# A graph-network and mixture-of-experts kernel: the experts' first layer with its units on partitions

## The chip, the cores and the metric

The kernel runs on one core of a Trainium2 chip. The metric is the device time of one execution in microseconds (us). Three executions of the kernel before took 544.52, 545.09 and 546.75 us; the median is 545.09 us.

## The reference

256 nodes with 512 features pass through four blocks, each added to its input: a graph convolution, a small table operation on the features, a message-passing layer over 8192 edges, and at last a mixture of experts. The change touches the last one only:

```python
# x: [256, 512] (layer-normalised: "tok"), 64 experts, hidden width 64 each
probs = softmax(x @ Wg + bg)                      # [256, 64]
topk_vals, topk_idx = top_k(probs, 2)
sparse_w = sum(one_hot(topk_idx, 64) * topk_vals[..., None], axis=-2)   # the gates
h = relu(einsum('bsd,edh->bseh', x, W1) + b1)     # first layer, all experts
expert_out = einsum('bseh,ehd->bsed', h, W2) + b2 # second layer
out = einsum('bse,bsed->bsd', sparse_w, expert_out) + x
out = layernorm(out) * gamma + beta
```

All 64 experts are computed for all tokens, and the gate (zero for all but two experts) multiplies the hidden units before the second layer. So the two layers are two dense products, 512 to 4096 and 4096 to 512.

## The kernel before

The program is written engine by engine: each engine has its own list of instructions in order, and waits on semaphores. A step f (0 to 7) of the experts' stage covers eight experts, which are 512 hidden units. Every float32 product is made of three products of rounded parts, called hi and lo: hi by hi, hi by lo, lo by hi. ScalarE makes the hi part with a copy, VectorE the lo part with a subtraction.

What each engine does in a step before:

- **TensorE** (`hidden`, L1122): tokens are the stationary operand and 512 units stream past, two chunks of 128 tokens with 12 matmuls of 512 columns each. The result has tokens on partitions, in PSUM `pb` or `pa` by the parity of f. Then `gated_transposes` (by way of L774): eight transposes of 128x128 turn the gated hidden units, so that units lie on partitions, into `pc`. Then `expert_out` (L1146): 24 matmuls of 512 columns, accumulating in `pg` over all steps. The order on the engine is transposes of f, hidden of f+2, expert_out of f.
- **VectorE**: adds the bias row (L1646) and does ReLU and gate in one operation (L1651), each twice per step; makes `gT_lo` (L1657), `fw1_lo` (L1506) and `fw2_lo` (L1510).
- **ScalarE**: makes `gT_hi` (L751), `fw1_hi` (L692) and `fw2_hi` (L701).
- **SyncE** issues the loads of 1 MB of first-layer weights (L365), 1 MB of second-layer weights (L368) and a bias row spread to all partitions (256 KB, L364) per step, into buffers of two.
- **GpSimd** gathers edge rows by indirect DMAs (L447) in the message-passing layer, which ends near 340 us. In the experts' stage it has only small powers (L467).

Ahead of the steps lie the logits (L1110), softmax and top 2 on VectorE and ScalarE (L1612 to L1635), hidden of step 0, two transposes of the gates (L774), hidden of step 1, and the product of the gates with the second-layer bias (L1165), in this order on TensorE. ScalarE copies the transposed gates to `gatesT` (L744) after it has made `fw1_hi` of step 2. The VectorE does the hidden units of step 0 right after the gates, and then `fw2_lo` of step 0, an addition to `x3` (L1673) and `fw1_lo` of step 2.

Elsewhere the message-passing layer already computes an update with weights stationary and 256 nodes streaming (L1079, 48 matmuls of 256 columns with the same three products).

Of the kernel before, what the change touches and what calls it, by code (L numbers as in the profile page):

```python
# [14 lines left out]
P = 128  # L15
# [5 lines left out]
def gnn_ffn_stack(nc, x, src, dst, edge_attr, w0, b0, w1, b1, w2, b2, w3, b3, w4, b4, gamma1, beta1,  # L21
# [14 lines left out]
    FS = EX * EH // HC  # L36
    assert (NC, DC, P % EA, NS % 2) == (2, 4, 0, 0)

    xs_rows = nc.dram_tensor("xs_rows", [N, D], F32)
    xd_rows = nc.dram_tensor("xd_rows", [N, D], F32)  # L40

    with ExitStack() as ctx:
# [160 lines left out]
        fb1_rows = sb("fb1_rows", [P, EX * EH], F32)  # L203
        fb2_sb = sb("fb2_sb", [EX, D], F32)
        g_sb = sb("g_sb", [P, NC, HC], F32)
# [3 lines left out]
        fw1_hi = sb("fw1_hi", [P, 2, XS, DC, EH], F32R)  # L209
        fw1_lo = sb("fw1_lo", [P, 2, XS, DC, EH], F32R)  # L210
# [39 lines left out]
        def l2_banks(s, half):  # L250
# [8 lines left out]
        ld_fb1 = (sem("ld_fb1_even"), sem("ld_fb1_odd"))  # L259
# [42 lines left out]
        logits_ps, neg_max, exp_sum, gates_ready, gatesT_ps, gatesT_ready, f1_sum = map(sem, (  # L302
            "logits_ps", "neg_max", "exp_sum", "gates_ready", "gatesT_ps", "gatesT_ready", "f1_sum"))
        f1_ps, f1_g, gT_ps, gT_ready, f2_ps, f2_chunk, fin_ready, stored = map(sem, (
            "f1_ps", "f1_g", "gT_ps", "gT_ready", "f2_ps", "f2_chunk", "fin_ready", "stored"))
# [8 lines left out]
        def _(sp):  # L314
# [46 lines left out]
            fb1_row = fb1.rearrange("e h -> (e h)")  # L361
# [32 lines left out]
        def _(pool):  # L394
# [70 lines left out]
            for n, (which, c) in enumerate((which, c) for which in (3, 4, 0) for c in range(NC)):  # L465
                pool.wait_ge(chunk_var, n + 1)
                pool.tensor_tensor(rstd[:, which, c:c + 1], var_eps[:, which, c:c + 1], minus_half[:, 0:1], ALU.pow).then_inc(chunk_rstd, 1)  # L467


        @block.scalar  # L470
        def _(act):
# [215 lines left out]
            def fw1_high(f, parity, first=False):  # L687
                act.wait_ge(ld_fw1[parity], 8 * (f - parity) + 16)
                if not first:

                    act.wait_ge(f1_ps, f - 1)
                act.activation(fw1_hi[:, parity], fw1_raw[:, parity], ACT.Copy).then_inc(fw1_hi_ready, 1)  # L692
# [53 lines left out]
            def gated_high(f, first=False, used=None, dest=gT_hi, source=pc):  # L746
                act.wait_ge(gT_ps, f + 1)
                if not first:

                    act.wait_ge(f2_ps, used or f)  # L750
                act.activation(dest[:, :, :], source.rearrange("p b (k n) -> p (b k) n", n=N), ACT.Copy).then_inc(gT_hi_ready, 1)  # L751

            def step(f, parity, fw1_more=True, fw2_more=True, first=False):
                gated_high(f, first)
                if fw1_more:
                    fw1_high(f + 3, 1 - parity)
                if fw2_more:
                    fw2_high(f + 1, 1 - parity, first)

            step(0, 0, first=True)  # L760
            with act.Fori(0, (FS - 4) // 2) as i:
                step(2 * i + 1, 1)
                step(2 * i + 2, 0)
            step(FS - 3, 1, fw1_more=False)

            gated_high(FS - 2, first=True, dest=gT2_hi, source=pb)
            fw2_high(FS - 1, 1)
            gated_high(FS - 1, used=FS - 2)


        @block.tensor
        def _(pe):
# [333 lines left out]
            pe.wait_ge(ld_wg, 32)  # L1106
# [7 lines left out]
            def hidden(f, parity):  # L1114

                pe.wait_ge(fw1_lo_ready, f + 1)
                dest = (pb, pa)[parity]
                for n in range(NC):
                    at = slice(n * P, (n + 1) * P)
                    for k in range(DC):  # L1120
                        for a, b in ((tokT_hi, fw1_hi), (tokT_hi, fw1_lo), (tokT_lo, fw1_hi)):
                            last = pe.matmul(dest[:, n, :], a[:, k, at], b[:, parity, :, k, :],  # L1122
                                             start=k == 0 and a is tokT_hi and b is fw1_hi, stop=k == DC - 1 and a is tokT_lo)
                last.then_inc(f1_ps, 1)

            def gated_transposes(f, first=False, dest=pc, left=None):

                pe.wait_ge(f1_g, 2 * f + 2)
                if not first:
                    pe.wait_ge(gT_ready, left or f)  # L1130
                view = dest.rearrange("p b (k n) -> p (b k) n", n=N)
                for n in range(NC):
                    for k in range(HC // P):
                        last = transposed(view[:, k, n * P:(n + 1) * P], g_sb[:, n, k * P:(k + 1) * P], P)
                last.then_inc(gT_ps, 1)

            def expert_out(f, parity, final=False, parts=(gT_hi, gT_lo)):

                pe.wait_ge(gT_ready, f + 1)
                pe.wait_ge(fw2_lo_ready, f + 1)  # L1140
                for n in range(NC):
                    at = slice(n * P, (n + 1) * P)
                    hi, lo = parts
                    for k in range(HC // P):
                        for a, b in ((hi, fw2_hi), (hi, fw2_lo), (lo, fw2_hi)):
                            last = pe.matmul(pg[:, n, :], a[:, k, at], b[:, parity, k, :],  # L1146
                                             start=False, stop=final and k == HC // P - 1 and a is lo)
                    if final:
                        last.then_inc(f2_chunk, 1)
                if not final:  # L1150
# [3 lines left out]
            hidden(0, 0)  # L1154
            pe.wait_ge(gates_ready, 1)
            for n in range(NC):
                last = transposed(pc[0:EX, 0, n * P:(n + 1) * P], gates[:, n, :], P)
            last.then_inc(gatesT_ps, 1)

            pe.wait_ge(neg_max, 1)  # L1160
            hidden(1, 1)
# [4 lines left out]

            def step(f, parity, more=True, first=False, final=False):
                gated_transposes(f, first)
                if more:
                    hidden(f + 2, parity)  # L1170
                expert_out(f, parity, final)

            step(0, 0, first=True)
            with pe.Fori(0, (FS - 4) // 2) as i:
                step(2 * i + 1, 1)
                step(2 * i + 2, 0)

            gated_transposes(FS - 3)
            hidden(FS - 1, 1)
            gated_transposes(FS - 2, first=True, dest=pb)  # L1180
            expert_out(FS - 3, 1)
            gated_transposes(FS - 1, left=FS - 2)
            expert_out(FS - 2, 0, parts=(gT2_hi, gT2_lo))
            expert_out(FS - 1, 1, final=True)


        @block.vector
        def _(dve):
# [315 lines left out]
            def fw1_low(f, parity):  # L1504
                dve.wait_ge(fw1_hi_ready, f + 1)
                dve.tensor_tensor(fw1_lo[:, parity], fw1_raw[:, parity], fw1_hi[:, parity].bitcast(F32), ALU.subtract).then_inc(fw1_lo_ready, 1)  # L1506
# [103 lines left out]
            dve.wait_ge(logits_ps, 1)  # L1610
            for c in range(NC):
# [27 lines left out]
            def gated(f, parity, first=False):  # L1639
                dve.wait_ge(f1_ps, f + 1)  # L1640
                dve.wait_ge(ld_fb1[parity], 8 * (f - parity) + 16)
                if not first:

                    dve.wait_ge(gT_ps, f)
                for c in range(NC):
                    dve.tensor_tensor(g_sb[:, c, :], (pb, pa)[parity][:, c, :], fb1_rows[:, bass.ts(f, HC)], ALU.add).then_inc(f1_sum, 1)  # L1646
                for c in range(NC):
                    dve.wait_ge(f1_sum, 2 * f + c + 1)
                    gate = gates[:, c, bass.ts(f, XS)].unsqueeze(2).broadcast_to((P, XS, EH))
                    by_expert = g_sb[:, c, :].rearrange("p (e h) -> p e h", h=EH)  # L1650
                    dve.scalar_tensor_tensor(out=by_expert, in0=by_expert, scalar=0.0, in1=gate,  # L1651
                                             op0=ALU.max, op1=ALU.mult).then_inc(f1_g, 1)

            def gated_low(f, parts=(gT_hi, gT_lo), source=pc):
                hi, lo = parts
                dve.wait_ge(gT_hi_ready, f + 1)
                dve.tensor_tensor(lo[:, :, :], source.rearrange("p b (k n) -> p (b k) n", n=N), hi[:, :, :].bitcast(F32),  # L1657
                                  ALU.subtract).then_inc(gT_ready, 1)

            def step(f, parity, fw1_more=True, fw2_more=True, last=False):  # L1660
# [54 lines left out]
```

## Time and profile before

| | |
|---|---|
| median of three executions | 545.09 us |
| the profiled execution | 544.7 us |
| its span, first to last instruction | 542.8 us |
| granted TensorE clock over the span | 0.996 |
| TensorE busy | 511.9 us, 94% |
| VectorE busy | 444.8 us, 82% |
| ScalarE busy | 382.2 us, 70% |
| GpSimd busy | 173.9 us, 32% |

The span leaves out 1.9 us of the execution. Busy time of TensorE is not a measure of its load, since matmuls overlap; the distance from one start to the next is. The experts' stage is the last 105 us of the span.

### The profile page before, as it was taken

Reading aid. Unit: us, or ns where it says so; the run is one execution under the profiler, and the core shown is the slowest. Engines: PE = TensorE matmul, PEld = TensorE weight load, DVE = VectorE, ACT = ScalarE, POOL = GpSimd, SP = SyncE. Lnnn points to the kernel's source line nnn. Section 1 sums busy time; section 2 is a strip of 40 time slices with the busy share of each in tenths; the row PEclk is TensorE's granted clock in tenths of the full one; section 3 lists DMA queues with packets and bytes.
Section 4 is the critical chain, followed back from the end, with each engine's and each line's share of the span. In section 5 each row is a group of like instructions: output and inputs, shape, how many; then the busy total and the mean of one; then the engine's idle time right before and its main releaser. Section 6 shows DMA issues by size and latency. Waiting matters only on the chain.

```text
span 542.8 us, 7268 instructions
## 1 busy us (share of the span) xinstructions
PE 511.9 (94%) x2609; PEld 419.6 (77%) x2609; DVE 444.8 (82%) x706; ACT 382.2 (70%) x407; POOL 173.9 (32%) x148
## 2 busy tenths in 40 slices
PE   4989887989999999999999999999898989999995
PEld 2756766878888888888888888888776777888884
DVE  7977547897988988898898898898877988755775
ACT  1478547798998998989989989999885533334420
POOL 2023377654265456446447437000000100000001
PEclk9999999999999999999999999999999999999998
DMA  8940165542252242343243244107009835566201
GB/s 233 292 101 2 39 182 174 161 143 82 74 156 74 86 149 77 97 135 96 83 130 107 86 116 120 37 1 251 1 0 262 283 98 174 176 181 217 104 2 39
DMA packets 38703, 65.42 MB, mean 121 GB/s; under 512 B 11348, under 2 KB 19800, under 8 KB 38680
## 3 DMA queue, kind: packets, MB, share of 16 engines
q1 hardware_dynamic: 29080, 33.66, 20.3%
q0 software_dynamic: 9600, 31.46, 19.6%
q8 instruction: 13, 0.21, 0.2%
q14 instruction: 10, 0.08, 0.1%
HBM read 63.54 MB, written 1.57 MB: 120 GB/s over the span
## 4 chain that ended last, share of the span: by engine, by line
PE 78%; DVE 12%; ACT 7%; issue 2%; DMA 0%; POOL 0%; DVEq 0%; SPq 0%
PE pc L960 27%; PE pg L972 9%; PE pg L1146 8%; PE pb L941 5%; PE pa L941 4%; PE pa L1122 4%; PE pb L1122 3%; PE pb L927 2%; PE pa L927 2%; PE pa L824 2%; PE pc L774 1%; PE pa L904 1%; DVE t L1376 1%; PE pb L1023 1%; PE pg L960 1%
## 5 line engine op out<-in xcount | busy, mean ns | idle before, releaser
L447 POOL DMA_INDIRECT edge_rows<-xs_rows,idx_rows x60 | 86.3, 1439 | 109.1 <-PE pa L941 86.4
L960 PE MATMUL pc<-w_hi,h_hi 128*128 128x512 f32 x232 | 91.8, 396 | 2.8 <-DVE pre L1410 1.5
L960 PE MATMUL pc<-w_hi,h_lo 128*128 128x512 f32 x232 | 90.4, 389 | 0.0
L960 PE MATMUL pc<-w_lo,h_hi 128*128 128x512 f32 x232 | 90.3, 389 | 0.0
L580 ACT ACTIVATE t<-t 128x1024 f32<-128x1024 f32 x62 | 65.6, 1058 | 13.8 <-DVE t L1370 12.8
L447 POOL DMA_INDIRECT edge_rows<-xd_rows,idx_rows x60 | 66.2, 1103 | 18.3 <-issue 18.0
L467 POOL TENSOR_TENSOR rstd<-var_eps,minus_half 128x1 f32<-128x1 f32 x6 | 4.9, 810 | 194.8 <-DVE var_eps L1577 194.8
L582 ACT ACTIVATE t<-t 128x1024 f32<-128x1024 f32 x62 | 65.8, 1062 | 2.0
L960 PEld LDWEIGHTS pc<-w_hi,h_hi 128*128 128x128 f32 x232 | 43.6, 188 | 11.8 <-issue 3.4
L960 PEld LDWEIGHTS pc<-w_hi,h_lo 128*128 128x128 f32 x232 | 43.5, 188 | 9.2
L960 PEld LDWEIGHTS pc<-w_lo,h_hi 128*128 128x128 f32 x232 | 43.6, 188 | 8.5
L1376 DVE SCALAR_TENSOR_TENSOR t<-t,pre 128x1024 f32<-128x1024 f32 x30 | 36.5, 1218 | 14.7 <-ACT t L582 14.7
L1366 DVE TENSOR_SCALAR t<-t 128x1024 f32<-128x1024 f32 x62 | 43.9, 708 | 4.5 <-ACT t L557 4.3
L972 PE MATMUL pg<-m_lo,ohd 128*128 128x512 f32 x120 | 46.7, 389 | 0.0
L972 PE MATMUL pg<-m_hi,ohd 128*128 128x512 f32 x120 | 46.7, 389 | 0.0
L1410 DVE TENSOR_TENSOR pre<-pc,b_rows 128x512 f32<-128x512 f32 x58 | 37.2, 682 | 7.9 <-PE pc L960 7.9
L1401 DVE TENSOR_TENSOR m_lo<-t,m_hi 128x1024 fp32r<-128x1024 f32 x30 | 36.7, 1223 | 6.5 <-ACT m_hi L596 6.5
L1370 DVE SCALAR_TENSOR_TENSOR t<-t 128x1024 f32<-128x1024 f32 x32 | 39.2, 1225 | 1.1
L569 ACT ACTIVATE t<-pre 128x1024 f32<-128x1024 f32 x30 | 31.6, 1052 | 11.1 <-DVE pre L1410 11.1
L1396 DVE TENSOR_TENSOR h_lo<-t,h_hi 128x1024 fp32r<-128x1024 f32 x32 | 37.7, 1216 | 1.1 <-ACT h_hi L589 1.1
L751 ACT ACTIVATE gT_hi<-pc 128x1024 fp32r<-128x1024 f32 x7 | 7.2, 1025 | 43.1 <-PE pc L774 43.1
L596 ACT ACTIVATE m_hi<-t 128x1024 fp32r<-128x1024 f32 x30 | 31.8, 1061 | 6.9 <-DVE t L1376 6.1
(336 smaller groups left out, 1197.3 us busy)
## 6 DMA issues: line engine op xcount, KB each, us to landing
fw_raw<-in_L_ffn_W_dram SPq DMA_DIRECT2D x16, 1024.0 KB, 7.5
w_sb<-in_L_gnn_W_dram SPq DMA_DIRECT2D x2, 2048.0 KB, 10.3
fb_rows<-in_L_ffn_b_dram SPq DMA_DIRECT2D x8, 256.0 KB, 5.9
ea_raw<-in_edge_attr_dram SPq DMA_DIRECT2D x8, 128.0 KB, 5.3
w_sb<-in_L_gnn_weight_dram SPq DMA_DIRECT2D x1, 1024.0 KB, 7.1
w_raw<-in_L_gnn_W_dram SPq DMA_DIRECT2D x1, 1024.0 KB, 7.8
w_sb<-in_L_gnn_W_dram SPq DMA_DIRECT2D x1, 1024.0 KB, 11.6
edge_rows<-xs_rows,idx_rows POOLq DMA_INDIRECT x60, 3.9
```

The source lines that it names most:

```text
L447: pool.indirect_dma_start(edge_rows[:, s % 2, which, t, :], None, (xs_rows, xd_rows)[which][:, :], bass.IndirectOffsetOnAxis(idx_rows[:, w ...
L580: act.activation(t[:, half], t[:, half], ACT.Ln, bias=1.0 if square_here else 2.0).then_inc(layer["ln"], 1)
L582: act.activation(t[:, half], t[:, half], ACT.Exp, scale=-1.0).then_inc(layer["r"], 1)
L941: last = pe.matmul(dest[:, t * P:(t + 1) * P], edge_rows[:, parity, which, t, cols], ident[:, :], start=False, stop=which == 1 and t == TP ...
L960: last = pe.matmul(dest[:, j, :], a[:, parity, k, at], b[:, k, :], start=n == 0, stop=n == 3 * DC - 1)
L972: last = pe.matmul(pg[:, n, :], ohd[:, parity, 2 * half + j, n * P:(n + 1) * P], part[:, half, j, :], start=first and half == 0 and j == 0 ...
L1122: last = pe.matmul(dest[:, n, :], a[:, k, at], b[:, parity, :, k, :], start=k == 0 and a is tokT_hi and b is fw1_hi, stop=k == DC - 1 and ...
L1146: last = pe.matmul(pg[:, n, :], a[:, k, at], b[:, parity, k, :], start=False, stop=final and k == HC // P - 1 and a is lo)
L1366: dve.tensor_scalar(t[:, half], t[:, half], EXP_CAP, None, ALU.min).then_inc(layer["cap"], 1)
L1370: dve.scalar_tensor_tensor(out=t[:, half], in0=t[:, half], scalar=2.0, in1=t[:, half], op0=ALU.add, op1=ALU.mult).then_inc(layer["square"], 1)
L1376: dve.scalar_tensor_tensor(out=t[:, half], in0=t[:, half], scalar=0.5, in1=pre, op0=ALU.subtract, op1=ALU.mult).then_inc(layer["y"], 1)
L1396: dve.tensor_tensor(h_lo[:, parity, 2 * half:2 * half + 2, :], t1[:, half], h_hi[:, parity, 2 * half:2 * half + 2, :].bitcast(F32), ALU.su ...
```

## The change

The first layer is turned round. A block of 128 units (two experts) becomes the stationary operand, and all 256 tokens stream past, so the hidden units come out with units on partitions. A step has 48 matmuls of 256 columns for 24 of 512. The transposes of each step go. Bias and ReLU become one ScalarE activation per block of 128 units, with the bias as a column. The gates must now lie on the same partitions as their units: the transposed gates are written to DRAM by a DMA from GpSimd and read back, each expert's row repeated to 64 partitions, two DMAs of 256 KB per step from GpSimd, two buffers. The loops are written out. PSUM for the first layer takes three buffers (`pb`, `pa`, `pc`), and TensorE's order becomes expert_out of f, hidden of f+3. The bias rows of the steps are replaced by one load of 16 KB, one transpose and one copy.

```diff
-            def load_fw(f, parity):
-                sp.dma_start(fb1_rows[:, bass.ts(f, HC)], rows(fb1_row[bass.ts(f, HC)], HC)).then_inc(ld_fb1[parity], 16)
+            sp.dma_start(fb1_nat[:, :], fb1.rearrange("e h -> (e h)").rearrange("(c p) -> c p", p=P)).then_inc(ld_wg, 16)
...
+            def load_gates(f):     # GpSimd
+                if f >= GS:        # GS = 2 buffers
+                    pool.wait_ge(f1_g, f - GS + 1)
+                of_step = gate_rows[f * XS:(f + 1) * XS, :].rearrange("(b h) n -> h b n", h=2)
+                for half in range(2):
+                    pool.dma_start(gate_of[half * EH:(half + 1) * EH, f % GS, :, :],
+                                   of_step[half].unsqueeze(0).broadcast_to((EH, HB, N))).then_inc(ld_gate[f % GS], 16)
+            pool.wait_ge(gatesT_ready, 1)
+            pool.dma_start(gate_rows[:, :], gatesT[:, :]).then_inc(gates_stored, 16)
+            pool.wait_ge(gates_stored, 16)
+            for f in range(FS):
+                load_gates(f)
...
-            fw1_high(2, 0)
             act.wait_ge(gatesT_ps, 1)
             act.activation(gatesT[:, :], pc[0:EX, 0, 0:N], ACT.Copy).then_inc(gatesT_ready, 1)
+            fw1_high(2, 0)
+            def rectified(f):      # ScalarE
+                act.wait_ge(f1_ps, f + 1)
+                if f >= 2:
+                    act.wait_ge(gT_ready, f - 1)
+                for b in range(HB):
+                    last = act.activation(g_sb[:, f % 2, b, :], blocks(hidden_ps(f))[:, b, :], ACT.Relu, bias=fb1_cols[:, f * HB + b:f * HB + b + 1])
+                last.then_inc(f1_relu, 1)
+            rectified(0)
+            for f in range(FS):
+                if f + 1 < FS:
+                    rectified(f + 1)
+                gated_high(f)
+                if f + 1 < FS:
+                    fw2_high(f + 1, (f + 1) % 2, f == 0)
+                if f + 3 < FS:
+                    fw1_high(f + 3, (f + 3) % 2)
...
+            def hidden(f):         # TensorE
+                pe.wait_ge(fw1_lo_ready, f + 1)
+                if f >= 3:
+                    pe.wait_ge(f1_relu, f - 2)
+                dest = blocks(hidden_ps(f))
+                for b in range(HB):
+                    if f == 1 and b == 1:
+                        pe.wait_ge(gates_ready, 1)
+                        for n in range(NC):
+                            last = transposed(pc[0:EX, 0, n * P:(n + 1) * P], gates[:, n, :], P)
+                        last.then_inc(gatesT_ps, 1)
+                    at = slice(b * P, (b + 1) * P)
+                    for k in range(DC):
+                        for a, t in ((fw1_hi, tokT_hi), (fw1_lo, tokT_hi), (fw1_hi, tokT_lo)):
+                            last = pe.matmul(dest[:, b, :], a[:, f % 2, k, at], t[:, k, :], ...)
+                last.then_inc(f1_ps, 1)
...
-            gated_transposes(f, first); hidden(f + 2, parity); expert_out(f, parity)
+            hidden(0); hidden(1); (gates by bias); hidden(2)
+            for f in range(FS):
+                expert_out(f)
+                if f + 3 < FS:
+                    hidden(f + 3)
...
+            def gated(f):          # VectorE
+                dve.wait_ge(f1_relu, f + 1)
+                dve.wait_ge(ld_gate[f % GS], 32 * (f // GS) + 32)
+                dve.tensor_tensor(g_sb[:, f % 2], g_sb[:, f % 2], gate_of[:, f % GS], ALU.mult).then_inc(f1_g, 1)
+            def gated_low(f):
+                hi, lo = gT[f % 2]
+                dve.wait_ge(gT_hi_ready, f + 1)
+                dve.tensor_tensor(lo[:, :, :], g_sb[:, f % 2], hi[:, :, :].bitcast(F32), ALU.subtract).then_inc(gT_ready, 1)
+            fw1_low(2, 0)
+            fw2_low(0, 0)
+            for c in range(NC):
+                dve.tensor_tensor(x3[:, c, :], x3[:, c, :], beta2_rows[:, :], ALU.add)
+            gated(0)
+            for f in range(FS):
+                gated_low(f)
+                if f + 1 < FS:
+                    gated(f + 1)
+                    fw2_low(f + 1, (f + 1) % 2)
+                if f + 3 < FS:
+                    fw1_low(f + 3, (f + 3) % 2)
```

Not shown: `fw1_hi` and `fw1_lo` are now laid out by k with the 512 units of a step in a row, so their copies write in runs of 64 elements; the last powers of GpSimd (for the final normalisation) stand after all the gate loads; and VectorE copies the bias columns out of PSUM before the logits.

## Rows read from the trace of the kernel before

**Rows 1.** The page: busy time, share of the span, instructions.
```profile
PE 511.9 (94%) x2609; PEld 419.6 (77%) x2609; DVE 444.8 (82%) x706; ACT 382.2 (70%) x407; POOL 173.9 (32%) x148
```

**Rows 2.** The chain that ended last: start us, us, what.
```profile
444.99 0.41 PE pc L774 x2
445.40 5.45 PE pa L1122 x24
450.85 1.91 PE pg L1165 x4
...
464.73 0.87 PE pc L774 x8
465.60 5.48 PE pa L1122 x24
471.08 5.44 PE pg L1146 x24
...
525.39 10.91 PE pg L1146 x48
536.39 0.70 DVE y L1688
```

**Rows 3.** Windows, one step: engine busy, clock, DMA share, GB/s.
```profile
464.50:476.30 11.80, 11.80 (x57) 9.84 (x56) 8.03 (x7) 4.63 (x3) 0.00 (x0) 1.00 0.63 202
```

**Rows 4.** Waits of TensorE from 434 us on: total, times, longest.
```profile
PE pc L774 <- DVE gates L1635: 0.8, 1, 0.8
```

**Rows 5.** Timeline of TensorE: start us, us, instruction.
```profile
409.88 0.28 PE L1079 MATMUL pc<-aggT_lo,w3b_hi 128*128 128x256 f32 x1
...
415.28 0.28 PE L1079 MATMUL pa<-aggT_lo,w3b_hi 128*128 128x256 f32 x1
...
438.45 0.48 PE L1122 MATMUL pb<-fw_hi,tokT_hi 128*128 128x512 f32 x1
```

**Rows 6.** One line of the code, L1079: duration ns min/median/max, starts.
```profile
L1079 PEld LDWEIGHTS pa<-aggT_hi,w3b_lo x8: 192/192/192, 412.5 to 415.0; 128*128 128x128 f32 x8
```

**Rows 7.** Timeline of VectorE in the experts' stage.
```profile
444.64 0.29 DVE L1635 TENSOR_TENSOR gates<-probs,chosen 128x128 f32<-128x128 f32 x1
...
449.58 1.28 DVE L1673 TENSOR_TENSOR x<-x,beta_rows 128x512 f32<-128x512 f32 x2
450.78 2.28 DVE L1506 TENSOR_TENSOR fw_lo<-fw_raw,fw_hi 128x2048 fp32r<-128x2048 f32 x1
...
526.56 2.29 DVE L1510 TENSOR_TENSOR fw_lo<-fw_raw,fw_hi 128x2048 fp32r<-128x2048 f32 x1 [3.38 <-ACT fw_hi L701]
```

**Rows 8.** Timeline of ScalarE in the experts' stage.
```profile
446.10 0.36 ACT L744 ACTIVATE gatesT<-pc 64x256 f32<-64x256 f32 x1
453.83 1.03 ACT L751 ACTIVATE gT_hi<-pc 128x1024 fp32r<-128x1024 f32 x1 [7.37 <-PE pc L774]
...
524.61 1.92 ACT L701 ACTIVATE fw_hi<-fw_raw 128x2048 fp32r<-128x2048 f32 x1 [4.49 <-PE pg L1146]
```

**Rows 9.** Timeline of GpSimd in the message-passing layer.
```profile
69.64 2.45 POOL L447 DMA_INDIRECT edge_rows<-xs_rows,idx_rows  x1 [0.30 <-issue]
...
73.64 0.95 POOL L447 DMA_INDIRECT edge_rows<-xs_rows,idx_rows  x1 [0.30 <-issue]
...
100.58 1.96 POOL L447 DMA_INDIRECT edge_rows<-xd_rows,idx_rows  x1 [0.30 <-issue]
```

**Rows 10.** Timeline of VectorE at the same times.
```profile
68.99 2.28 DVE L1361 TENSOR_TENSOR w_lo<-w_raw,w_hi 128x2048 fp32r<-128x2048 f32 x1
...
99.31 2.40 DVE L1396 TENSOR_TENSOR h_lo<-t,h_hi 128x1024 fp32r<-128x1024 f32 x2
```

**Rows 11.** DMA issues: engine, count, KB each, median us to landing.
```profile
edge_rows<-xs_rows,idx_rows POOLq DMA_INDIRECT x60, 3.9
...
xs_rows<-xs SPq DMA_DIRECT2D x2, 256.0 KB, 2.2
```

**Rows 12.** The tile `xs_rows`: its stores and its gathers together.
```profile
DMA to landing us min/median/max: 2.0/3.9/5.7
```

More of the change, by code:

```diff
@@ L1111, in _ @@
             last.then_inc(logits_ps, 1)
-            def hidden(f, parity):
+            def hidden(f):
                 pe.wait_ge(fw1_lo_ready, f + 1)
-                dest = (pb, pa)[parity]
+                if f >= 3:
[10 more added lines that the diff above has]
+                        for a, t in ((fw1_hi, tokT_hi), (fw1_lo, tokT_hi), (fw1_hi, tokT_lo)):
+                            last = pe.matmul(dest[:, b, :], a[:, f % 2, k, at], t[:, k, :],
+                                             start=b % 2 == 0 and k == 0 and a is fw1_hi and t is tokT_hi,
+                                             stop=b % 2 == 1 and k == DC - 1 and t is tokT_lo)
+                last.then_inc(f1_ps, 1)
@@ L1118, in hidden, with expert_out @@
+            def expert_out(f):
+                pe.wait_ge(gT_ready, f + 1)
+                pe.wait_ge(fw2_lo_ready, f + 1)
+                hi, lo = gT[f % 2]
                 for n in range(NC):
                     at = slice(n * P, (n + 1) * P)
[L1120 to L1144, printed above, removed]
+                    for k in range(HB):
                         for a, b in ((hi, fw2_hi), (hi, fw2_lo), (lo, fw2_hi)):
-                            last = pe.matmul(pg[:, n, :], a[:, k, at], b[:, parity, k, :],
-                                             start=False, stop=final and k == HC // P - 1 and a is lo)
-                    if final:
+                            last = pe.matmul(pg[:, n, :], a[:, k, at], b[:, f % 2, k, :],
+                                             start=False, stop=f == FS - 1 and k == HB - 1 and a is lo)
@@ L1149, in expert_out @@
+                    if f == FS - 1:
                         last.then_inc(f2_chunk, 1)
-                if not final:
+                if f < FS - 1:
                     last.then_inc(f2_ps, 1)
             pe.wait_ge(tokT_lo_ready, NC)
[L1154 to L1158, printed above, removed]
+            hidden(0)
             pe.wait_ge(neg_max, 1)
-            hidden(1, 1)
+            hidden(1)
@@ L1165, in _ @@
                 pe.matmul(pg[:, n, :], gatesT[:, n * P:(n + 1) * P], fb2_sb[:, :], start=True, stop=False)
[L1167 to L1184, printed above, removed]
+            hidden(2)
+            for f in range(FS):
+                expert_out(f)
+                if f + 3 < FS:
+                    hidden(f + 3)
         @block.vector
@@ L1636, in _ @@
             dve.wait_ge(gates_ready, 1)
[L1639 to L1655, printed above, removed]
-                dve.wait_ge(gT_hi_ready, f + 1)
-                dve.tensor_tensor(lo[:, :, :], source.rearrange("p b (k n) -> p (b k) n", n=N), hi[:, :, :].bitcast(F32),
-                                  ALU.subtract).then_inc(gT_ready, 1)
-            def step(f, parity, fw1_more=True, fw2_more=True, last=False):
-                gated_low(f)
-                if not last:
-                    gated(f + 1, 1 - parity)
-                if fw1_more:
-                    fw1_low(f + 3, 1 - parity)
-                if fw2_more:
-                    fw2_low(f + 1, 1 - parity)
-            gated(0, 0, True)
+            def gated(f):
[3 more added lines that the diff above has]
+            def gated_low(f):
+                hi, lo = gT[f % 2]
+                dve.wait_ge(gT_hi_ready, f + 1)
+                dve.tensor_tensor(lo[:, :, :], g_sb[:, f % 2], hi[:, :, :].bitcast(F32), ALU.subtract).then_inc(gT_ready, 1)
+            fw1_low(2, 0)
             fw2_low(0, 0)
```

77 lines of the change are left out of this document (34 added, 43 removed).

## The prediction, made before the run

> **What bounds the kernel now.** I read the page's busy shares first: TensorE is busy 94% of the span, VectorE 82% [rows 1]. That is a hint only, so I went to the chain that ended last. From 438.45 us, where hidden of step 0 starts [rows 5], to 536.4 us, where VectorE takes over [rows 2], the chain is nearly all TensorE, in pieces that repeat: eight transposes 0.87 us, 24 matmuls of hidden 5.48 us, 24 matmuls of expert_out 5.44 us, together 11.79 us a step. The window of one step agrees: TensorE is busy in all of it, VectorE 8.03 of 11.80 us, ScalarE 4.63 us, the DMA engines 63% at 202 GB/s and the granted clock is full [rows 3]. The waits of TensorE list one interruption in the steps' part, 0.8 us for the gates [rows 4]. So in this stage time is the sum of TensorE's work; an edit counts if it changes that sum or makes TensorE wait. From 438.45 to 536.4 are 97.95 us.
>
> **What goes.** Eight groups of transposes, 8 x 0.87 = 7.0 us. The wait for the gates: TensorE asks for them after the first quarter of hidden of step 1. Hidden of step 0 ends at 438.45 + 5.76 = 444.2 (its new length is worked out below), a quarter more is 445.65. The gates come at 444.64 + 0.29 = 444.93 [rows 7], some 0.2 us later with the copy of the bias columns ahead of them. So the 0.8 us go too.
>
> **What is added on TensorE.** The nearest rows are those of L1079, the same shape (128x128 weights, 256 columns, same three products, new weights each time): from 409.88 to 415.28 are 45 starts in 5.40 us, 0.120 us each [rows 5]. Hidden becomes 48 x 0.120 = 5.76 us against 24 of 512 columns in about 5.46 us: +0.3 us a step. Eight steps 46.1 us, eight expert_out 43.5 us, transposes of the gates 0.41, gates by bias 1.91 [rows 2], small starts of groups (5.46 to 5.48 where 24 x 0.227 is 5.44) 0.3: 92.2 us.
>
> **The other engines in a step of 11.2 us.** VectorE does the gate product and gT_lo, 1.2 us each (like the 128x1024 rows of two in 2.40 us [rows 10]), and two weight differences of 2.28 us [rows 7]: 7.0 us, less than the 8.03 of before. ScalarE does four activations of 256 columns, at most 0.36 us each by the row of gatesT, gT_hi 1.03 us and two weight copies of 1.92 us [rows 8]: 6.3 us. Neither is near 11.2. What TensorE needs next is made early enough: calling T the start of expert_out f, the two weight copies of ScalarE are let go by expert_out f-1, which ends at T - 5.76; then come two copies (3.8) and the second difference (2.3), so fw1_lo of f+3 is there at T + 0.5 or so, and hidden f+3 wants it at T + 5.44. The strided writes of the weight copies I cost at nothing: they move whole runs of 64 elements; doubled, the copies (7.6 us for 3.8) would use up about all of this cover.
>
> **The end.** fw2_hi of step 7 starts when expert_out 5 is done (524.61), then fw2_lo (526.56 + 2.29), then gT_lo [rows 8, 7]: 1.9 + 2.2 + 1.2 + gaps = 5.5 to 5.6 us. Before, a group of transposes and expert_out 6 covered it (0.87 + 5.44); now only expert_out 6 does. TensorE waits some 0.15 us.
>
> **The gates' way through DRAM** is what no row shows whole. On TensorE: rest of hidden 1 after the transposes ends at 446.05 + 36 x 0.120 = 450.4, gates by bias 452.3, hidden 2 458.05, then expert_out 0 wants gT_lo of step 0. VectorE and ScalarE: gatesT ready 446.45 (0.36 us after the transposes), fw1_hi of step 2 448.35, fw1_lo 450.6, fw2_lo 452.85, the two additions to x3 (1.28 [rows 7]) 454.1. The gate product, gT_hi and gT_lo take 1.2 + 1.03 + 1.2 = 3.45 us. So gates for step 0 that lie in SBUF by 458.05 - 3.45 = 454.6 cost nothing; each us later is a us lost, as the gate product is at the head of VectorE's queue, with fw2_lo of step 1 and fw1_lo of step 3 behind it (the latter wanted at 463.5, made at about 463.1, so it slips along with the rest).
>
> The store: between 2.0 us (shortest landing) and 3.9 us (median of GpSimd's DMAs) [rows 12, 11]; I take the middle, 2.9, since a store of SyncE took 2.2 but this one goes by GpSimd. The two loads: GpSimd issues one DMA of 128 rows in 0.95 us and another 0.30 later [rows 9]. If a load of 256 rows costs it no more, the second lands 1.25 + 3.9 = 5.15 us after the start; if the issue doubles with the rows, 2.2 + 4.85 = 7.05 us. I take the middle, 6.1. Together 446.45 + 2.9 + 6.1 = 455.45: 0.9 us late. Lower bound 446.45 + 2.0 + 1.25 + 2.0 = 451.7, no loss; upper 446.45 + 3.9 + 7.05 = 457.4, 2.8 us lost. Loads of later steps have over a step of cover (they are let go by the gate product two steps earlier, 22 us ahead).
>
> The Trainium skill, "DMA: Bandwidth & Descriptors", section on the anatomy of a DMA on the GpSimd path, gives a fit of 2.0 us plus bytes by 436 GB/s, which makes an estimate of 2.15 us for the 64 KB store and 3.2 us for 512 KB of loads: the gates would lie there near 452 us and nothing would be lost. The median of 3.9 us for GpSimd's gathers here is longer than that.
>
> **The sum.** 92.2 + 0.15 + 0.9 = 93.25 us against 97.95: 4.7 us less, 544.7 - 4.7 = 540.0 us for a profiled execution. The median of the runs shown is 0.4 us above the profiled one, so 540.4. What comes before 438.45 and after TensorE's end stays: fewer bytes ahead of the first weights hide behind the message-passing layer's work.
>
> **Rivals.** *Gates fully hidden* (the lower bound): 5.6 us less, 539.1, as a median 539.5. For it speaks that a plain store took only 2.2 us; against it the 3.9 of GpSimd's own.
>
> *GpSimd waits for VectorE.* Of the gathers, the one at 69.64 took 2.45 us, 1.5 more than usual, and VectorE's operation with two SBUF inputs ended at about 71.2; the one at 100.58 took 1.96, and such an operation ended near 101.6 [rows 9, 10]: each ends some 0.95 us after VectorE's. In the gates' window VectorE runs such operations back to back, from 448.35 to 454.1. If plain DMAs wait in the same way, one operation each, the first load is issued at 450.6, the second after 452.85, and lands at 456.75 to 457.7: 2.2 to 3.1 us lost, 541.3 to 542.2. If GpSimd loses every time until VectorE is idle, it starts at 454.1 and lands at 459.25 to 461.15: 4.7 to 6.6 us lost, 543.8 to 545.7. Against it: the gathers read indices from SBUF, and a plain DMA has none. The Trainium skill, "SBUF — State Buffer", section "Who interferes with whom", says that a VectorE instruction with two SBUF inputs contends with a GpSimd instruction that reads SBUF, and not with one that only writes; by this rule the two rows agree, and a plain load would not wait.
>
> *Ends slower: the weight loads bind.* Each of the 384 matmuls has a weight load of its own, which lasts 0.192 us in the rows of L1079 [rows 6], longer than the 0.120 between starts. If over a long stretch they did not overlap, hidden would take 48 x 0.192 = 9.2 us, 3.7 more a step, 28 us in all: about 569 us. From 0.120 + 4.7 / 384 = 0.132 us a matmul on, the gain is gone; slower by over 0.5% from 0.139. Against it: 48 in a row ran at 0.120.
>
> *Weights come late.* The DMA engines were 63% busy at 202 GB/s in 11.8 us, 7.4 us for 2.36 MB a step. Now 2.62 MB: 8.2 us of 11.2, or 9.8 if the gate loads, each to half the partitions, cost double. Should it pass 11.2, every step grows: at 12.0 us the loss is 0.8 x 6 = 5 us, about 545 us.
>
> **Chances.** The forecast (0.2 to 2.8 us lost, 539.3 to 542.3 as a median) 0.46; gates fully hidden 0.23; GpSimd waits 0.19, half of it on each side of the bound; weight loads bind 0.06; weights late 0.06. About 0.5% (2.7 us) is what a measurement of this kernel can tell, so faster means under 542.4. Faster: 0.46 + 0.23 + some 0.07 = 0.76; same 0.14; slower 0.10. The range leaves out the two last and the worst of the waiting: 538.6 (hidden, and noise) to 543.4.
>
> **What the profile after would show.** No L774 on g_sb; hidden in pieces of 5.8 us; steps of 11.2 us; one wait of TensorE ahead of the first expert_out, for gT_lo, which itself waits for the gate load; VectorE at some 7 us a step. I am wrong if the distance between 256-column matmuls is not 0.120, if the first gates land after 458, or if TensorE waits inside the steps.

## The result, and the profile after

The changed kernel took 541.32 us in the median of nine executions (540.0 to 543.24), the kernel before 544.59 beside it (544.4 to 546.75). The ratio is 0.9931, with a 95% interval of 0.9911 to 0.995: faster by 0.7%, clear of the noise and small. The prediction said 540.4, range 538.6 to 543.4. The profiled execution took 540.24 us (predicted 540.0) with a span of 538.0 us. Of all executions below, two of one kernel (549.54 and 550.43 us) count as a slower state, over 1.5% above its fastest, and are left out of its ratio.

The chain that ended last, after (start us, us, what), to set against [rows 2]:

```profile
438.80 5.82 PE pb L1162 x48
444.62 1.44 PE pa L1162 x12
446.06 0.22 PE pc L805 x2
446.28 4.27 PE pa L1162 x36
450.54 1.91 PE pg L1191 x4
452.45 5.88 PE pc L1162 x48
458.34 5.69 PE pg L1176 x24
464.02 5.70 PE pb L1162 x48
469.72 5.48 PE pg L1176 x24
475.20 5.76 PE pa L1162 x48
...
514.81 16.75 PE pg L1176 x72
...
531.65 0.70 DVE y L1680
```

The transposes are gone, and the transposes of the gates (L805) lie inside hidden of step 1 with no wait. `hidden` is now L1162 and `expert_out` L1176. Hidden is 5.7 to 5.9 us long (5.46 before), a step 11.2 us (464.02 to 475.20) or 11.4 (475.20 to 486.56). The stage lasts from 438.61 (first matmul of hidden 0) to 531.65: 93.0 us, against 97.95 before and 93.25 predicted.

The gates' way on GpSimd and VectorE, from the timelines (start us, us, instruction, idle before):

```profile
446.99 0.62 POOL L491 DMA_DIRECT2D gate_rows<-gatesT  x1 [12.30 <-ACT gatesT L772]
449.28 2.48 POOL L487 DMA_DIRECT2D gate_of<-gate_rows  x4 [1.67 <-DMA gate_rows<-gatesT]
```

```profile
448.60 2.29 DVE L1518 TENSOR_TENSOR fw_lo<-fw_raw,fw_hi 128x2048 fp32r<-128x2048 f32 x1 [3.39 <-ACT fw_hi L721]
...
454.54 1.23 DVE L1656 TENSOR_TENSOR g_sb<-g_sb,gate_of 128x1024 f32<-128x1024 f32 x1 [0.25 <-DMA gate_of<-gate_rows]
```

VectorE waited 0.25 us for the first gates; the store took 2.3 us from issue to the next issue, the two loads 5.3 us. GpSimd issued four plain loads in 2.48 us, 0.62 each, while VectorE ran operations with two SBUF inputs back to back (from 448.60 us on): it did not wait for VectorE.

A window of 12 us after, a little more than a step, to set against [rows 3] (engine busy, clock, DMA share, GB/s):

```profile
466.00:478.00 12.00, 12.00 (x81) 11.03 (x80) 7.95 (x6) 7.18 (x9) 2.46 (x4) 1.00 1.05 312
```

TensorE is full as before. New is the DMA share: 1.05 where [rows 3] has 0.63. But this window lies where the loads bunch. Over the whole stage the share is 0.60, and 0.44 before (windows of TensorE, first after, then before):

```profile
438.00:530.00 92.00, 92.00 (x584) 1.00 0.60 173
```

```profile
438.00:530.00 92.00, 91.19 (x433) 1.00 0.44 140
```

### The profile page after: what moved, and what is told of

Its sections match the earlier page's. It is cut to its first block, busy times and chain, and to the rows that moved or that the text cites. A ratio compares the mean times of both kernels' runs of the same rounds, so it can differ in the third digit from the quotient of the medians.

```text
span 538.0 us, 7477 instructions
## 1 busy us (share of the span) xinstructions
PE 508.5 (95%) x2738; PEld 424.1 (79%) x2738; DVE 435.5 (81%) x683; ACT 395.0 (73%) x439; POOL 184.5 (34%) x165
## 4 chain that ended last, share of the span: by engine, by line
PE 79%; DVE 11%; ACT 5%; issue 3%; DMA 0%; POOL 0%; DVEq 0%; SPq 0%; POOLq 0%
PE pc L991 27%; PE pg L1003 9%; PE pg L1176 8%; PE pb L972 5%; PE pa L972 4%; PE pb L1162 3%; PE pa L1162 3%; PE pb L958 2%; PE pa L958 2%; PE pc L1162 2%; PE pa L855 2%; DVE t L1388 1%; PE pa L935 1%; PE pb L1054 1%; PE pg L991 1%
## 5 line engine op out<-in xcount | busy, mean ns | idle before, releaser
L991 PEld LDWEIGHTS pc<-w_hi,h_lo 128*128 128x128 f32 x232 | 43.5, 188 | 9.2
L598 ACT ACTIVATE t<-pre 128x1024 f32<-128x1024 f32 x30 | 31.6, 1053 | 11.2 <-DVE pre L1422 11.2
L618 ACT ACTIVATE h_hi<-t 128x1024 fp32r<-128x1024 f32 x32 | 32.0, 1045 | 1.7 <-DVE t L1388 1.7
```

Source lines behind the costliest of these rows:

```text
L991: last = pe.matmul(dest[:, j, :], a[:, parity, k, at], b[:, k, :], start=n == 0, stop=n == 3 * DC - 1)
```

## The experiments

Times are medians with the lowest and highest execution; "changed" is the changed kernel. Since several kernels vary by 3 us from one execution to the next, lowest times are compared too (changed: 540.0 in the first nine; before: 544.4). The kernel before ran beside every group, and its lowest time stays at 544.3 to 544.5, so lowest times of different groups may be set side by side; the changed kernel's own go from 539.8 to 540.0, so a difference of 0.2 us between them says little.

**The changed kernel again, twice.** No edit.

> The changed kernel unaltered, for the spread of its times beside the others of this group. Its nine runs went from 540.0 to 543.2 us, while the profiled one (540.2) lost only some 0.3 us to the gates. Theory: in the longer runs the gates' way through DRAM lands later, and TensorE waits for it; then the spans here again go from 538 to 541 us. Rival: the longer times come from the stages ahead of the experts, which the kernel before has too (544.4 to 546.75); then all kernels of this group shift together.

> The changed kernel unaltered, beside the one with fillers. By the theory of the clock its executions are 540.0 to 543.2 us with a third or more over 541.3, median 541.3; by the rival both have the same.

Measured: 541.36 us (540.03 to 543.0), ratio 0.9921 (0.9898 to 0.9943); and 540.69 (539.8 to 543.33), ratio 0.9919 (0.9894 to 0.9944). The kernel before varied in the same way beside them (544.45 to 547.11). The profile of the first, of an execution of 540.66 us, has a wait inside the steps that the first profile has not: hidden of step 4 waits 0.4 us for its weights, which landed 17.3 us after issue (a piece of its chain; then waits of TensorE):

```profile
453.85 17.27 DMA fw_raw<-in_L_ffn_W_dram
```

```profile
PE pa L1162 <- DVE fw_lo L1518: 0.4, 1, 0.4
```

The profile of the second fell on a long execution, 542.98 us. Its gates cost nothing worth the name; what is long is hidden of step 0, and the granted clock says why (windows of TensorE: busy, clock, DMA share, GB/s; then the chain):

```profile
434.00:436.00 2.00, 1.35 (x8) 1.00 0.00 0
436.00:438.50 2.50, 2.25 (x14) 0.71 0.00 0
438.50:441.00 2.50, 2.50 (x13) 0.50 0.03 7
441.00:444.00 3.00, 3.00 (x17) 0.52 0.67 209
```

```profile
439.84 7.61 PE pb L1162 x48
447.45 1.42 PE pa L1162 x12
```

7.61 us for 5.82: TensorE ran at 1.2 of its 2.4 GHz until 443 us or so. The logits ahead of it were slower too, so it began 1.0 us later (439.84 for 438.80). So the first theory fell: what made this execution long lies ahead of the gates. One long execution of the unaltered kernel was profiled; that the others are long for the same reason is not shown.

**Gates without the way through DRAM.**

```diff
-                of_step = gate_rows[f * XS:(f + 1) * XS, :].rearrange("(b h) n -> h b n", h=2)
+                of_step = fw2[f * XS:(f + 1) * XS, 0, 0:N].rearrange("(b h) n -> h b n", h=2)
...
-            pool.wait_ge(gatesT_ready, 1)
+            for f in range(FS):
+                load_gates(f)
```

The store of the gates now stands behind the loads, and this kernel scales the hidden units by rows of an input, not by the gates.

> The gate loads take their rows from an input tensor and start once the last of the four early powers is done, so nothing of the gates' way through DRAM can be late (the experts' outputs are then scaled by other numbers; bytes, DMAs and shapes are the same). Theory: the profile gains 0.3 us, the wait ahead of the first expert_out, against the changed kernel, and its longer runs come back to 540: median about 540.0, spread under 1 us. Rival, the spread is not the gates': the median differs by 0.3 us only and the spread stays 3 us.

Measured: 540.55 us (539.8 to 541.46), ratio 0.99 (0.9879 to 0.9921). The lowest is 0.2 us under the changed kernel's beside it (540.03): the lateness of the gates is worth 0.2 us at most, since the unaltered kernel reached 539.8 in another group. The first expert_out takes 5.58 us here and 5.69 in the changed kernel, which puts it at 0.1. Three of its six executions took 541.3 to 541.5, so the spread is not the gates' alone. The profile, one of these, has hidden of step 0 at 7.20 us with the clock at 0.50. The theory was half right: near enough in the size, not in the spread.

**The transposes' time put back.**

```diff
+                for n in range(NC):
+                    for k in range(HB):
+                        transposed(dest[:, k, n * P:(n + 1) * P], tok[:, n, k * P:(k + 1) * P], P)
                 for b in range(HB):
```

> Eight transposes of 128x128 are put back ahead of every hidden layer of the changed kernel, into the PSUM that it overwrites next. Theory, the stage is the sum of TensorE's work: 8 x 0.87 = 7.0 us more than the changed kernel, less the 0.3 us that the first one hides of the gates' lateness: about +6.7, median 547. Rival, the transposes had been hidden in part by something else that TensorE would have waited for: +4 us or less.

Measured: 547.34 us (546.5 to 548.45), ratio 1.0056 (1.004 to 1.0071), lowest 6.5 us over the changed kernel's lowest where the theory had 6.7 and the rival 4 or less. So what TensorE has to do is what the stage costs: the eight groups of transposes are worth 6.5 us of 7.0.

**The kernel before, with the gates' transposes inside hidden of step 1.**

```diff
                 for n in range(NC):
+                    if with_gates and n == 1:
+                        pe.wait_ge(gates_ready, 1)
+                        for c in range(NC):
+                            last = transposed(pc[0:EX, 0, c * P:(c + 1) * P], gates[:, c, :], P)
+                        last.then_inc(gatesT_ps, 1)
...
-            pe.wait_ge(gates_ready, 1)
-            for n in range(NC):
-                last = transposed(pc[0:EX, 0, n * P:(n + 1) * P], gates[:, n, :], P)
-            last.then_inc(gatesT_ps, 1)
```

> The kernel before with one part of the change alone: the gates are transposed in the middle of hidden of step 1, not ahead of it. Theory: the wait of 0.8 us for the gates goes, median 543.8 to 544.0 where before is 544.6. Rival: the hidden layer of step 1 then ends when something else is not ready (gated units of step 0 at 447.4, gatesT, hidden weights of step 2), and nothing is gained.

Measured: 545.2 us (544.0 to 547.04) beside 544.63, ratio 1.0006 (0.999 to 1.0021): the medians tell nothing. The lowest is 0.4 us under the lowest of before (544.36), and the spans of the profiles differ by 0.6 (542.2 for 542.8). The wait for the gates is gone; hidden of step 2 waits instead:

```profile
PE pb L1127 <- DVE fw_lo L1506: 0.3, 1, 0.3
```

So alone this part seems to give about half of its 0.8 us, by the lowest times and the two profiles; the median of 543.8 to 544.0 that the theory named did not come. In the changed kernel VectorE makes that weight part first, and the wait doesn't come.

**The store made twice.**

```diff
-            pool.dma_start(gate_rows[:, :], gatesT[:, :]).then_inc(gates_stored, 16)
-            pool.wait_ge(gates_stored, 16)
+            for trip in range(2):
+                pool.dma_start(gate_rows[:, :], gatesT[:, :]).then_inc(gates_stored, 16)
+                pool.wait_ge(gates_stored, 16 * (trip + 1))
```

> The changed kernel with the store of the gates made twice, one after the other, so the gates come one DRAM store (2.3 us from issue to the next issue) later. Theory: the gates' way has no cover left, so all of it is lost: +2.1 to +2.3 us against the changed kernel. Rival: it has cover of a us or more and the 0.3 us seen came from something else: under +1.3 us.

Measured: 544.33 us (543.9 to 547.65), ratio 1.0003 (0.9985 to 1.0021): the gain is gone. Lowest to lowest it is +3.9 us for 2.2 us of delay (the second store was issued at 452.25, the first load at 454.46). It costs more than it lasts. The profile is of a long execution (547.17 us) with the clock at 0.50 from 437 to 443 us, which makes hidden of step 0 7.42 us long; the waits below come after that drop. VectorE waits for gates twice (timeline), and TensorE ahead of the first expert_out (waits):

```profile
459.61 1.22 DVE L1657 TENSOR_TENSOR g_sb<-g_sb,gate_of 128x1024 f32<-128x1024 f32 x1 [2.35 <-DMA gate_of<-gate_rows]
...
465.01 1.23 DVE L1657 TENSOR_TENSOR g_sb<-g_sb,gate_of 128x1024 f32<-128x1024 f32 x1 [1.82 <-DMA gate_of<-gate_rows]
```

```profile
PE pg L1177 <- DVE gT_lo L1662: 1.9, 1, 1.9
```

The loads, now issued from 454.5 on, meet 2 MB of weights that SyncE issues at 456.2 and 456.9; those for step 1 land 8.6 us after issue, and hold up the weight parts queued behind them on VectorE (hidden of step 3 begins at 470.7). The way of the gates has no cover left, as the theory said, but its size was missed: 2.1 to 2.3 us were expected. A later load met other loads here and took longer itself.

**More gate loads.**

```diff
+                if f >= GS:
+                    pool.wait_ge(ld_spare, 16 + 32 * (f - GS))
+                    for half in range(2):
+                        pool.dma_start(gate_spare[half * EH:(half + 1) * EH, :, :],
+                                       of_step[half].unsqueeze(0).broadcast_to((EH, HB, N))).then_inc(ld_spare, 16)
```

> The changed kernel with every gate load from step 2 on made a second time into a spare tile that nothing waits for (but the next such load): 0.5 MB more a step. Theory: the DMA engines are full only from 453 to 466 us, where two weight loads and up to six gate loads meet, and later have room, so the loss is that of the start: hidden of step 4 or 5 waits 0.5 to 2 us, no loss per step after that. Rival, weights come late in every step once the bytes pass 3 MB a step: +3 to +5 us.

Measured: 547.59 us (545.14 to 550.12), ratio 1.004 (1.0013 to 1.0068), lowest +5.1 us over the changed kernel's. The theory fell. The rival had the size right (+3 to +5 us), but not the way: weights don't come late in every step. The DMA engines stay full until 514 us, and TensorE waits late in the stage, nearly all of it once, ahead of hidden of step 6 (windows of TensorE; then its waits):

```profile
478.00:490.00 12.00, 12.00 (x80) 1.00 1.06 289
490.00:502.00 12.00, 7.56 (x42) 0.91 1.06 285
502.00:514.00 12.00, 11.54 (x65) 0.81 1.03 255
```

```profile
PE pb L1168 <- DVE fw_lo L1524: 4.9, 1, 4.9
```

A load of 1 MB of weights took up to 23.2 us. After the pause the granted clock is 0.81 in the window, and that hidden layer takes 7.83 us for 5.7. An earlier form of this experiment, the same bytes loaded a second time into the gates' own buffers, gave no time; the expectation for it had been nothing, within 0.5 us, with +3 to +5 us as its rival.

**The fourth hidden layer ahead of the first expert_out.**

```diff
             hidden(2)
+            hidden(3)
             for f in range(FS):
                 expert_out(f)
-                if f + 3 < FS:
-                    hidden(f + 3)
+                if f + 4 < FS:
+                    hidden(f + 4)
```

(with `rectified`, `fw1_high` and `fw1_low` moved along, and the additions to x3 to step 1)

> The fourth hidden layer is computed ahead of the first expert_out (all later ones move along), which PSUM of three buffers allows, so that the gates have 5.8 us more until they are wanted. Theory: same as with early gates, 0.3 us less than the changed kernel in a profile and no long runs; median about 540.0. Rival: the moved weight copies of ScalarE and VectorE make hidden of step 3 wait (wanted at 458.3, made at about 456.3 by my count), or the four expert_outs in a row at the end (5.44 us each) run ahead of what VectorE and ScalarE make (4.7 and 4.5 us a step); either costs 0.5 to 2 us and the median is 541 to 542.

Measured: 541.75 us (539.84 to 542.39), ratio 0.9916 (0.9894 to 0.9938): no faster than the changed kernel beside it (541.36), and the long executions stay, so the theory fell. Hidden of step 4 waits 0.5 us for its weights, which landed 11.8 us after issue among the gate loads (chain; then waits of TensorE):

```profile
454.69 11.84 DMA fw_raw<-in_L_ffn_W_dram
466.52 0.02 issue
466.54 1.93 ACT fw_hi L721
468.47 0.02 issue
468.50 2.30 DVE fw_lo L1521
```

```profile
PE pa L1164 <- DVE fw_lo L1521: 0.5, 1, 0.5
```

The cover that the gates gained, the weights lacked.

**The same, with the last second-layer weights in free buffers.**

```diff
+        fw2_parts = lambda f: (fw1_hi[:, 0], fw1_lo[:, 0]) if f == FS - 1 else (fw2_hi[:, f % 2], fw2_lo[:, f % 2])
```

(used where these parts are written and read, with the waits to match, and the order of the experiment above)

> As the kernel with the fourth hidden layer ahead, and the rounded second-layer weights of the last step go to the first-layer buffers, free by then, so they needn't wait for expert_out of step 5. Theory: takes away the wait ahead of the last expert_out (some 0.1 us in the changed kernel, up to 0.3 with the deeper order): median 539.8. Rival: no difference from the kernel without it, as gT_lo of step 7 ends last and not the weights.

Measured: 544.43 us (540.26 to 550.43), ratio 0.9968 (0.9944 to 0.9992), so slower than the kernel without this edit (541.75). Neither the theory nor the rival had that. Its profile, of an execution of 540.39 us, shows no new wait. No long execution of it has been profiled, and what makes them long stays open.

**The same order, with the weights of step 0 first on VectorE.**

```diff
-            fw1_low(2, 0)
             fw2_low(0, 0)
+            fw1_low(2, 0)
```

> The order with the fourth hidden layer ahead, and VectorE makes fw2_lo of step 0 before fw1_lo of step 2, in the 3.4 us in which it waits for ScalarE, so that SyncE issues the second-layer weights of step 2 at 447.5 and the first-layer weights of step 4 at 451, not at 453.3 and 454. Theory, in the kernels with the fourth hidden layer ahead and in the changed one the weights of step 4 land late among the gate loads (11.8 and 17.3 us for 1 MB): hidden of step 4 no longer waits, the stage takes 92.4 us for 93.4, best time 539.3, median 0.3 to 1 us under that kernel. Rival, the gate loads now meet the second-layer weights instead and the gates come after 460.5: expert_out of step 0 waits and it is no faster.

Measured: 541.68 us (539.81 to 544.84), ratio 0.9923 (0.9896 to 0.9949). In the profile, of the longest execution, hidden of step 4 waits 1.4 us, so the theory fell: the weights land in 8.2 us at most, but now the gates' store lies beside them and takes 3.9 us in all, and VectorE waits 3.1 us for the gates (until 462.3), with the weight parts queued behind. The rival named these late gates and no gain, but put the wait at the first expert_out. Moving a load only moved the meeting. Most of the length is again the clock: hidden of step 0 took 7.50 us.

**Fillers for the clock, on this order and on the changed kernel.**

```diff
-            keep_clock(36, w4_hi[:, 0, 0:P], w4_hi[:, 1, :])
+            keep_clock(38, w4_hi[:, 0, 0:P], w4_hi[:, 1, :])
             for n in range(NC):
                 ...
                 last.then_inc(tokT_ps, 1)
+                pe.matmul(pb[:, 0, :], w4_hi[:, 0, 0:P], w4_hi[:, 1, :], start=True, stop=True)
```

> As the kernel before it in this group, with four more 512-column matmuls that only keep TensorE busy, in the gaps between 433 and 438 us (two after the 36 that are there, one after each group of transposes). Theory: the long executions are those in which TensorE is granted 0.50 of its clock from about 438 us on, in hidden of step 0 (7.2 to 7.4 us for 5.8), after those gaps; then they vanish here, lowest time +0.3 us at most, median 0.7 to 1 us lower and within 1 us of the lowest. Rival, the drop comes whatever TensorE does there, or the spread is of the weights' loads: median and spread as without them.

> The changed kernel with the four matmuls in the gaps between 433 and 438 us alone (two after the 36, one after each group of transposes), and no other edit. Theory: the drop of the granted clock to 0.50 from about 437 to 443 us, seen in three of the nine profiles of kernels with the new first layer, doesn't happen; executions are 540.0 to 541 us where nothing dropped in the first 80 us either, up to 542 where it did, and none reaches 542.5; median 540.5. Rival: long executions of 542 to 543 us as often as in the kernel without the fillers beside it.

Measured: with the deeper order 540.44 us (539.82 to 542.13), ratio 0.9905 (0.9886 to 0.9925). On the changed kernel alone 540.07 us (539.82 to 540.40), ratio 0.9905 (0.9888 to 0.9923), where the theory had 540.5. All six executions of the latter lie within 0.6 us; of the unaltered kernel beside it three of six were over 541.3, and 12 of 21 in all its groups. The two ratios' intervals overlap (0.9894 to 0.9944 for the unaltered kernel beside it), so what shows is the missing long executions, not a lower best time. Its windows and the head of its chain, of its fastest execution, to set against those of the long execution above:

```profile
434.00:436.00 2.00, 1.96 (x12) 1.00 0.00 0
436.00:438.50 2.50, 2.38 (x19) 1.00 0.00 0
438.50:441.00 2.50, 2.50 (x23) 1.00 0.03 7
441.00:444.00 3.00, 3.00 (x27) 1.00 0.88 260
```

```profile
438.56 5.75 PE pb L1163 x48
444.31 1.43 PE pa L1163 x12
```

The fillers fill gaps that were waits anyway, and cost nothing that shows (lowest 539.82 for 539.8). The Trainium skill, "TensorE: Matmul & The Clock Gate", section on the clock gate, says that the throttled state is the default and activity releases it; the two sets of windows fit that (1.35 against 1.96 us of work from 434 to 436, 0.50 against 1.00 after it). They don't show what decides it. The first profile of the changed kernel has the same gaps and kept its clock, and the one with early gates had fuller ones and lost it (434 to 436 us and 438.5 to 441 us of each):

```profile
434.00:436.00 2.00, 1.43 (x8) 1.00 0.00 0
...
438.50:441.00 2.50, 2.50 (x23) 1.00 0.03 7
```

```profile
434.00:436.00 2.00, 1.62 (x9) 1.00 0.07 12
...
438.50:441.00 2.50, 2.50 (x14) 0.50 0.93 233
```

So with the gaps the drop comes in some executions, and what tells these from the others stays open. The one execution of 542.1 us with the deeper order had its drop elsewhere: its experts' stage begins 1.9 us late, and the clock was 0.92 from 30 to 60 us.

This version, the changed kernel with fillers, has the lowest median of all that were run.

## Why the prediction was right, and where it missed

- *The sum on TensorE.* Predicted 92.2 us of work and 93.25 in all; measured 93.0 in the profiled execution. Hidden 46.1 predicted, and 46.05 by the pieces (5.82, 1.44 and 4.27, 5.88, 5.70, 5.76, 5.71, 5.76, 5.71). The distance of 0.120 us read from L1079 held over 384 matmuls. Putting the transposes back cost 6.5 us of 7.0, so this mechanism is shown by an experiment.
- *The wait for the gates* (0.8 us) went as said. Alone it is worth about half, by the lowest times, since another wait stands behind it.
- *The other engines.* VectorE works 6.9 us in most steps, as said (7.0), and 8.9 in the one from 464.02 to 475.20. ScalarE's activations took 0.47 us each, where the prediction had at most 0.36, without effect.
- *The gates' way* is the term that was mis-sized: 0.9 us late was predicted, and it is 0.1 to 0.2 (0.2 between the lowest times with and without it; expert_out 0 takes 5.69 us, and 5.58 with early gates). That is at or under the lower end of the band of the forecast (0.2 to 2.8 us lost), and nearer to its rival *gates fully hidden*, which gave 539.1 us for the profiled execution. From the end of gatesT (446.69) to the gate product (454.54) are 7.85 us, where 9.0 were said: the store took 2.3 and not 2.9, a plain load is issued in 0.62 us and not 0.95 or more, and the gates were there 5.3 us after the loads' start and not 6.1. The prediction's other estimate, 2.15 us for the store and 3.2 for the loads, was good for the store and 2 us short for the loads.
- *The loads of later steps* were given 22 us of cover. For the first of them that was wrong: the load of step 2 was issued at 456.06 and its gates were wanted by 464.8, and VectorE waited 0.3 us for it, 0.8 us in the repeated run. The gate product of step 2 follows that of step 0 by 10.6 us (454.54 to 465.11), not by two full steps.
- *Instead* the expert_outs grew, which the prediction did not see: 5.60 and 5.47 us in turn, where 5.44 stood before, and 16.75 for the last three (3 x 5.44 = 16.3). All eight take 44.6 us where the prediction had 43.5. Of the 1.1 us, 0.1 is the gates' lateness, 0.2 lies about the start of the last one (predicted 0.15), and 0.8 is left where the prediction had 0.3 for the starts of groups. So the sum came out near by luck in part: one term was 0.8 us too large, another 0.5 too small. It isn't the start of a group that is slow. In the expert_outs of the even steps all starts are some 0.233 us apart, in the odd ones 0.228, whatever stands ahead of them: step 6, which follows another expert_out, has 0.233 too. Why was not tried.
- *Outside the span* the execution takes 2.2 us where it took 1.9 (540.24 and 538.0); the version with fillers has the same 2.2, and the kernel before with one part 1.9. This 0.3 us was not counted. It fits the written-out loops, but also the number of GpSimd's DMAs: with 12 more gate loads it is 2.5 us (547.34 and 544.8). Neither was tried by itself.
- *The median.* The prediction set it 0.4 us above the profiled execution, from three executions. It was 1.1 above. Twelve of 21 executions are over 541.3 us; the one of these that was profiled had a clock drop that cost 2.8 us, and the drop in the profile with early gates cost 1.4. That it falls on all twelve is not shown. The kernel before has long executions too (up to 547.1).
- *GpSimd waits for VectorE*: no. Plain loads are issued at 0.62 us each beside VectorE's two-input operations. The Trainium skill, "SBUF — State Buffer", section "Who interferes with whom", says that such an operation doesn't contend with a GpSimd instruction that only writes SBUF. The rows agree with it, if the issue of a plain load is of that kind.
- *Weight loads bind*: no, 0.120 us throughout. (The price given for it was a little off: 9.2 us is 3.4 us more than 5.76, and 28 us on 540.0 make 568.)
- *Weights come late*, given 0.06, came in small. The prediction's 8.2 to 9.8 us of DMA in a step is right as a range: in the window of the stage the gates' queue took 19.5% of 92 us for 4.26 MB (238 GB/s), the weights' 40.4% for 11.54 MB (310 GB/s), 9.0 us a step. But the loads bunch, so that the engines are full from 453 to 490 us. The prediction named a wait of TensorE inside the steps as a sign of being wrong: the first profile has none, but in the repeated run hidden of step 4 waits 0.4 us for its weights, and 0.5 and 1.4 us in two of the altered orders. Half a megabyte more a step and the gain is lost.
- *The band.* The prediction has 539.3 us as the lower end of the forecast's median. That is 0.2 us lost for a profiled execution; with its own 0.4 us on top it is 539.7.

The two queues in that stretch, of the changed kernel (packets, MB, share of 16 engines, from 438 to 530 us):

```profile
q1 hardware_dynamic: 8368, 11.54, 40.4%
q0 software_dynamic: 1312, 4.26, 19.5%
```

## What to carry to other kernels

Where one engine's work is the stage, price a change by the distance between starts of the nearest row of the same shape, not by the duration of an instruction: 0.120 us here, where the duration in the rows was 0.28. A route through DRAM for a small tile took 8 us here and fitted, with nothing to spare, behind the 12 us of matmuls between the gates' transposes and the first expert_out. But look at what its loads meet: the repeated rows took more DMA time per byte than the weights, and loads that went out later also landed more slowly. And where a kernel varies by some tenths of a per cent, look at the granted clock behind the gaps before explaining medians: four filler matmuls took 0.6 us off the median, beside 4.3 us of the whole change in the same group.

## What the runs showed of the hardware beyond that

- In four of ten profiles of kernels with the new first layer and no fillers the granted clock fell to 0.50 for 3 to 6 us, from 437 or 438.5 us on. TensorE was busy 1.26 to 1.62 us of the 2.0 from 434 to 436 us in these four, and 1.41 to 1.67 in the six whose clock stayed at 1.00, so that share alone does not tell them apart. With fillers on the changed kernel, 1.96 us busy, it stayed at 1.00 in the one profile, and none of the six executions was long.
- Plain DMAs on GpSimd's queue are issued in 0.62 us each, the indirect ones of this kernel in 0.95.
- The loads that repeat one row of 1 KB to 64 partitions moved 238 GB/s of busy DMA time, the 1 MB weight loads beside them 310.
- In every profile of the new first layer, waits aside, the starts of expert_out's matmuls are 0.233 us apart in even steps and 0.228 in odd ones, up to step 4; in the first profile so too in steps 5 to 7.
